# Seven-product LoRA layer: three products accumulate in one PSUM bank each, and the preparation is reordered

**Profiler page.** How to read it: one execution, slowest core, us unless ns; L and a number is a source line. 1 busy time by engine, 2 the same in 40 slices (tenths; PEclk the granted TensorE clock), 3 DMA queues, 4 the chain that set the end, 5 groups by cost and what they waited for, 6 DMA issues and landing times.

```text
span 731.2 us, 18772 instructions
## 1 busy us (share of the span) xinstructions
PE 722.1 (99%) x5828; PEld 719.3 (98%) x5828; DVE 584.1 (80%) x971; ACT 373.0 (51%) x624; POOL 107.6 (15%) x148
## 2 busy tenths in 40 slices
PE   8899999999999999999999999999999999999997
PEld 8799999999999999999999999999999999999997
DVE  2997787788788788778778878778877878877874
ACT  4755554455555445555445555445555544555541
POOL 1701111011111011111101111101111110111110
PEclk9999999999999999999999999999999999999999
DMA  9438678789877879977778987787987787897853
GB/s 284 105 80 178 143 171 173 164 175 189 157 172 166 159 165 194 184 151 166 162 163 182 186 162 159 169 162 167 195 162 168 162 157 165 194 186 145 168 161 117
DMA packets 227817, 121.92 MB, mean 167 GB/s; under 512 B 206931, under 2 KB 207444, under 8 KB 227798
## 3 DMA queue, kind: packets, MB, share of 16 engines
q0 software_dynamic: 18000, 65.54, 39.2%
q1 hardware_dynamic: 209794, 56.13, 38.9%
q10 hardware_dynamic: 4, 0.01, 0.0%
HBM read 88.09 MB, written 33.55 MB: 166 GB/s over the span
## 4 chain that ended last, share of the span: by engine, by line
PE 97%; DVE 2%; ACT 0%; issue 0%; POOL 0%; POOLq 0%
PE acc L677 31%; PE acc L684 30%; PE acc L681 29%; PE acc L713 4%; PE acc L773 1%; PE acc L794 1%; DVE W_lo L630 1%; PE acc L783 0%; PE acc L764 0%; ACT TA_hi L435 0%; DVE TA_hi L504 0%; DVE B_split L643 0%; DVE B_split L640 0%; DVE x_turned L475 0%; DVE out_sb L600 0%
## 5 line engine op out<-in xcount | busy, mean ns | idle before, releaser
L681 PE MATMUL acc<-W_lo,x_hi 128*128 128x256 f32 x1784 | 357.1, 282 | 0.0
L681 PEld LDWEIGHTS acc<-W_lo,x_hi 128*128 128x128 f32 x1784 | 295.7, 196 | 0.0
L677 PE MATMUL acc<-TA_hi,x_hi 128*128 128x256 f32 (+1 forms) x1024 | 220.0, 296 | 0.9 <-DVE W_lo L630 0.9
L684 PE MATMUL acc<-TA_hi,x_lo 128*128 128x256 f32 (+1 forms) x1024 | 213.5, 289 | 0.0
L397 ACT COPY held<-acc 128x512 f32<-128x512 f32 x127 | 74.6, 587 | 203.9 <-PE acc L684 203.9
L677 PEld LDWEIGHTS acc<-TA_hi,x_hi 128*128 128x128 f32 x1024 | 167.7, 195 | 1.3 <-DVE W_lo L630 1.3
L684 PEld LDWEIGHTS acc<-TA_hi,x_lo 128*128 128x128 f32 x1024 | 161.0, 196 | 0.0
L541 DVE TENSOR_TENSOR out_sb<-acc,held 128x512 f32<-128x512 f32 x126 | 86.7, 688 | 83.9 <-PE acc L713 43.9
L684 PE MATMUL acc<-TB_hi,x_lo 128*128 128x256 f32 x760 | 153.2, 283 | 0.0
L677 PE MATMUL acc<-TB_hi,x_hi 128*128 128x256 f32 x760 | 153.0, 283 | 0.0
L390 ACT ACTIVATE B_split<-B_raw 32x2048 fp32r<-32x2048 f32 x64 | 122.6, 1916 | 0.8
(11 more groups left out here) (66 smaller groups left out, 442.6 us busy)
## 6 DMA issues: line engine op xcount, KB each, us to landing
x_blk<-in_x SPq DMA_DIRECT2D x256, 128.0 KB, 5.8
out<-out_sb POOLq DMA_DIRECT2D x63, 512.0 KB, 3.7
out_sb<-in_x POOLq DMA_DIRECT2D x62, 512.0 KB, 6.2
A_raw<-in_L_cond_lora_As SPq DMA_DIRECT2D x128, 64.0 KB, 3.9
B_raw<-in_L_cond_lora_Bs SPq DMA_DIRECT2D x128, 64.0 KB, 2.1
W_lands<-in_L_cond_W SPq DMA_DIRECT2D x2, 1024.0 KB, 6.3
out_sb<-in_L_cond_W SPq DMA_DIRECT2D x1, 1024.0 KB, 6.3
held<-in_L_cond_W SPq DMA_DIRECT2D x1, 1024.0 KB, 8.7
```

Source lines behind the costliest of these rows:

```text
L677: pe.matmul(acc[:, 2 * at + n, 0:OQ + n * h_columns], left(x_hi, i, kt), columns(i, kt, n, h_columns), start=first and kt == 0, stop=False ...
L681: pe.matmul(acc[:, 2 * at + n, 0:OQ], left(x_hi, i, kt), W_lo[:, i, kt, OQ * n:OQ * (n + 1)], start=False, stop=False, skip_group_check=no ...
L684: last = pe.matmul(acc[:, 2 * at + n, 0:OQ + n * h_columns // 2], left(x_lo, i, kt), columns(i, kt, n, h_columns // 2), start=False, stop= ...
```

**Starting point.**

| what | value |
|---|---|
| time, median of 3 (range) | 734.03 us (733.66 to 734.5) |
| profiled execution: time, span | 733.03 us, 731.2 us |
| TensorE busy (matmul) | 722.1 us, 99% of the span |
| VectorE / ScalarE / GpSimd busy | 584.1 / 373.0 / 107.6 us |
| chain that ended last | PE 97%, DVE 2% |
| granted TensorE clock, mean | 1.0 of full speed |

**Reference program.**

```python
x + (einsum('bti,oi->bto', x, W) + b
     + einsum('btr,bro->bto', einsum('bti,bir->btr', x, lora_As[slot]), lora_Bs[slot]) * 2.0)
# x (128, 64, 1024), W (1024, 1024), b (1024), lora_As (32, 1024, 16), lora_Bs (32, 16, 1024),
# slot (128) of 0..23; all f32
```

**Modification.** S2_T2, S4_B22 and S3_T3 go to one bank with 512-column matmuls (S2_T2 and S3_T3 of the last window do not), and so do their low-rank products. A12_B21 accumulates onto A11_B11, and S3_T3 onto S2_T2. The output sums are formed in another order: VectorE has six operations a window where it had four, ScalarE two 512-column copies where it had four. B11 is loaded in two halves, B22 ahead of x, warm-up matmuls go from 18 to 11, and the bias operations of VectorE stand elsewhere.

```diff
-    WARM_UP = 18
+    WARM_UP = 11
...
+        A_BANK, Z_BANK, V_BANK, X_BANK, S_BANK = 0, 2, 4, 6, 7
+        BANK_OF = {A11_B11: A_BANK, A12_B21: A_BANK, S1_T1: Z_BANK, A22_T4: V_BANK,
+                   S2_T2: X_BANK, S3_T3: X_BANK, S4_B22: S_BANK}
...
# SyncE
-            load_W(B11)
+            load_W(B11, 2)
             load_W(B12)
+            load_W(B22)
             load_x_blocks(0)
             sp.dma_start(slots[:, :], slots_dram).then_inc(slots_loaded, 16)
-            load_W(B22)
             load_W(B21)
...
# ScalarE
+            def copy_p1(p):
+                act.wait_ge(product_done, p * PRODUCTS + A11_B11 + 1)
+                if reused(p):
+                    act.wait_ge(sum_done, (p - 1) * SUMS + C21_PART + 1)
+                else:
+                    act.wait_ge(W_set, AT[A22_T4, 1] + 1)
+                nc.scalar.copy(halves(held[:, P1_HELD]), two_banks(A_BANK)).then_inc(copied, 1)
+            def copy_h(p, i, n, g):
                 act.wait_ge(product_done, p * PRODUCTS + i + 1)
                 if reused(p):
                     act.wait_ge(h_rows_done, p * PER)
+                nc.scalar.copy(h_parts[:, n, g], acc[:, BANK_OF[i] + 1, OQ:OQ + 2 * RR]).then_inc(copied, 1)
+            def copy_c11(p):
+                act.wait_ge(lora_done, p * 4 + L11 + 1)
+                if reused(p):
+                    act.wait_ge(stored[0], p * 16)
+                else:
+                    act.wait_ge(W_set, AT[A22_T4, 1] + 1)
+                nc.scalar.copy(halves(out_sb[:, 0, 0:OH]), two_banks(A_BANK)).then_inc(c11_done, 1)
             def window(p, b):
                 x_high(S3_T3, p)
+                copy_p1(p)
                 B_high(p, 0)
+                copy_h(p, S1_T1, 1, 0)
+                if exists(p + 1):
+                    x_high(A11_B11, p + 1)
                 B_high(p, 2 * Q)
                 if exists(p + 1):
                     x_high(S1_T1, p + 1)
+                copy_h(p, A12_B21, 0, 0)
                 if exists(p + 1):
                     x_high(A12_B21, p + 1)
+                copy_h(p, A22_T4, 1, 1)
                 if exists(p + 1):
                     x_high(A22_T4, p + 1)
                     A_high(p + 1)
+                    x_high(S2_T2, p + 1)
+                if not is_last(p):
+                    copy_c11(p)
                 if exists(p + 1):
                     x_high(S4_B22, p + 1)
...
# ScalarE, preparation
+            W_high(S4_B22, 0)
             x_high(A11_B11, 0)
-            W_high(S4_B22, 0)
             W_high(S4_B22, 1)
...
# VectorE
+            def sum_g(p):
+                dve.wait_ge(copied, p * COPIES + P5_H_OUT + 1)
+                dve.wait_ge(product_done, p * PRODUCTS + S1_T1 + 1)
+                if reused(p):
+                    dve.wait_ge(sum_done, p * SUMS)
+                nc.vector.tensor_tensor(halves(held[:, G_HELD]), two_banks(Z_BANK), halves(held[:, P1_HELD]),
+                                        ALU.add).then_inc(sum_done, 1)
+            def part_12(p):
+                dve.wait_ge(product_done, p * PRODUCTS + S2_T2 + 1)
+                dve.wait_ge(sum_done, p * SUMS + G_SUM + 1)
+                if reused(p):
+                    dve.wait_ge(stored[0], p * 16)
+                nc.vector.tensor_tensor(out_sb[:, 0, OH:O], acc[:, X_BANK], held[:, G_HELD], ALU.add
+                                        ).then_inc(sum_done, 1)
+            def sum_12(p):
+                dve.wait_ge(product_done, p * PRODUCTS + S4_B22 + 1)
+                dve.wait_ge(lora_done, p * 4 + L12 + 1)
+                dve.wait_ge(sum_done, p * SUMS + C12_PART + 1)
+                nc.vector.tensor_tensor(out_sb[:, 0, OH:O], acc[:, S_BANK], out_sb[:, 0, OH:O], ALU.add
+                                        ).then_inc(sum_done, 1)
+            def part_21(p):
+                dve.wait_ge(product_done, p * PRODUCTS + S3_T3 + 1)
                 dve.wait_ge(copied, p * COPIES + P1_OUT + 1)
+                if reused(p):
+                    dve.wait_ge(stored[1], p * 16)
+                nc.vector.tensor_tensor(out_sb[:, 1, 0:OH], acc[:, X_BANK], held[:, P1_HELD], ALU.add
+                                        ).then_inc(sum_done, 1)
+            def sum_21(p):
                 dve.wait_ge(lora_done, p * 4 + L21 + 1)
+                dve.wait_ge(sum_done, p * SUMS + C21_PART + 1)
+                where = halves(out_sb[:, 1, 0:OH])
+                nc.vector.tensor_tensor(where, two_banks(V_BANK), where, ALU.add).then_inc(sum_done, 1)
+            def sum_22(p):
                 dve.wait_ge(lora_done, p * 4 + L22 + 1)
+                dve.wait_ge(sum_done, p * SUMS + G_SUM + 1)
+                nc.vector.tensor_tensor(out_sb[:, 1, OH:O], acc[:, X_BANK], held[:, G_HELD], ALU.add
+                                        ).then_inc(sum_done, 1)
...
# VectorE, a window
+                    part_21(p - 1)
+                    sum_21(p - 1)
                 x_low(S3_T3, p)
+                turn_x(p + 1)
                 if exists(p - 1):
-                    sum_22(p - 1, 1 - b)
-                if exists(p + 1):
-                    turn_x(p + 1)
+                    sum_22(p - 1)
                 B_low(p)
-                if exists(p + 1):
-                    sum_x(p + 1)
-                    A_difference(p + 1)
+                sum_g(p)
+                sum_x(p + 1)
+                A_difference(p + 1)
+                x_low(A11_B11, p + 1)
+                x_low(S1_T1, p + 1)
                 h_split(p)
-                if exists(p + 1):
-                    for i in (A11_B11, S1_T1, A12_B21, A22_T4):
-                        x_low(i, p + 1)
-                    A_low(p + 1)
-                    x_low(S2_T2, p + 1)
-                sum_11(p, b)
-                if exists(p + 1):
-                    x_low(S4_B22, p + 1)
-                sum_12(p, b)
+                part_12(p)
+                x_low(A12_B21, p + 1)
+                x_low(A22_T4, p + 1)
+                A_low(p + 1)
+                x_low(S2_T2, p + 1)
+                sum_12(p)
+                x_low(S4_B22, p + 1)
...
# VectorE, preparation
             W_low(A11_B11, 1)
-            W_low(S1_T1, 0)
-            turn_x(0, [0])
-            W_low(S1_T1, 1)
-            turn_x(0, [1])
             dve.wait_ge(bias_done, 1)
             nc.vector.scalar_tensor_tensor(B_split[BIAS, 1], B_split[BIAS, 0].bitcast(F32), bias_part[BIAS, 0:1],
                                            B_raw[BIAS, 0], ALU.mult, ALU.add).then_inc(bias_done, 1)
-            dve.wait_ge(bias_done, 2)
-            nc.vector.tensor_scalar(B_split[BIAS, 0], B_split[BIAS, 1].bitcast(F32), 1.0, None, ALU.mult
-                                    ).then_inc(bias_done, 1)
+            W_low(S1_T1, 0)
+            W_low(S1_T1, 1)
+            turn_x(0, [0])
             W_low(S4_B22, 0)
+            turn_x(0, [1])
             W_low(S4_B22, 1)
...
             W_low(A22_T4, 1)
+            dve.wait_ge(bias_done, 2)
+            nc.vector.tensor_scalar(B_split[BIAS, 0], B_split[BIAS, 1].bitcast(F32), 1.0, None, ALU.mult
+                                    ).then_inc(bias_done, 1)
...
# TensorE
+            def step(i, p, kt):
+                at = BANK_OF[i]
+                if i in TB_OF and not (is_last(p) and at == X_BANK):
+                    start = kt == 0 and i != S3_T3
+                    pe.matmul(acc[:, at], left(x_hi, i, kt), TB_hi[:, TB_OF[i], kt], start=start, stop=False,
+                              skip_group_check=True)
+                    pe.matmul(acc[:, at], left(x_hi, i, kt), W_lo[:, i, kt], start=False, stop=False,
+                              skip_group_check=True)
+                    return pe.matmul(acc[:, at], left(x_lo, i, kt), TB_hi[:, TB_OF[i], kt], start=False,
+                                     stop=kt == KH - 1, skip_group_check=True)
...
+                if at in (X_BANK, S_BANK):
+                    last = pe.matmul(acc[:, at], hT[:, n], B_split[:, n, OH * half:OH * (half + 1)],
+                                     start=False, stop=True, skip_group_check=True)
+                else:
+                    for q in range(2):
+                        first = OH * half + OQ * q
+                        last = pe.matmul(acc[:, at + q, 0:OQ], hT[:, n], B_split[:, n, first:first + OQ],
+                                         start=start, stop=True, skip_group_check=True)
...
# TensorE, a window
+                    pe.wait_ge(c11_done, p)
+                product(A11_B11, p)
+                if reused(p):
+                    pe.wait_ge(sum_done, (p - 1) * SUMS + C21_PART + 1)
+                    lora(p - 1, 1, 1, X_BANK)
+                product(S1_T1, p)
                 pe.wait_ge(copied, p * COPIES + P1_OUT + 1)
+                product(A12_B21, p)
+                if reused(p):
+                    pe.wait_ge(sum_done, (p - 1) * SUMS + C21_SUM + 1)
+                product(A22_T4, p)
+                if reused(p):
```

(208 more changed lines are left out.)

22 lines of the change are left out of this document (removed).

**Effect.** The kernel needs nearly the same time, 0.44% less.

The changed kernel takes 731.17 us (median of 6 runs, 728.14 to 733.15) against 734.07 us: a ratio of 0.9956, interval 0.9942 to 0.997. That is faster, but by 2.9 us where 16 were forecast, and outside the forecast range of 713.5 to 723.5.

What follows compares the result with a forecast made beforehand. TensorE's nearly idle-free stream was taken to set the end. 734.0 us less 15.5 (widened matmuls) less 2 (preparation) plus 1.5 (late h_split in window 0) gave 718.0 us, range 713.5 to 723.5.

Steps and rivals of the forecast that it cites:

- The direction: Whole kernel: the change makes it faster, chance 0.95; within 0.2% 0.01, slower 0.04.
- a stream on TensorE that nothing holds up: Whole kernel: TensorE holds 97% of the chain of waits, so a shorter stream is worth its full length without new waits.
- 13 ns for each pair of matmuls made one: TensorE in the windows: 38 pairs become single matmuls, saving 0.49 us a window, 15.5 us over the kernel.
- Two microseconds from the preparation: Preparation: the S4_B22 split no longer waits behind VectorE's bias operations and turns start earlier, saving 2 us.
- 1.5 us of waiting in window 0: Window 0: the second bias operation, now ahead on VectorE, makes h_split late, costing about 1.5 us.
- No wait in the steady windows: Steady windows: h_split ends at 15.9 us, low-rank products want it at 16.4, so half a microsecond is left.

**Why the prediction was wrong.**

The direction was right, and so was the picture of a stream on TensorE that nothing holds up; the size of the main term was not.

**The step that failed: 13 ns for each pair of matmuls made one.** The forecast was 0.49 us a window, 38 such pairs, from a pair of 256 columns at 0.24 us and a matmul of 512 columns at 0.227 us. The second number was read in the preparation, where the weights (the negated identity) lie side by side. In the windows the weights are every second element of x's parts, and there a matmul of 512 columns takes 0.234 us. So the widened stretch shrank by 0.21 us, the four products beside it grew by 0.07, and a window fell from 21.65 to 21.51 us: 30 windows gave 4.2 us where about 15 were forecast. That the weights are strided is the main cause of the small gain, and it is shown: with nothing changed but weights read as neighbouring elements (which mixes the rows, so the outputs are not those wanted), the changed kernel took 720.5 us and 21.19 us a window, and the same edit of the kernel before left it at 733.9 us (ratio 0.9996, 0.9987 to 1.0006) and 21.65 us. With neighbouring weights the widening is worth 21.65 - 21.19 = 0.46 us, nearly the forecast 0.49; with the strided ones, undoing it alone gave 21.64 us, so it is worth 0.13. In these kernels a stride of the weights costs nothing behind 256 columns and about 6 ns behind 512. Alternating S2_T2 between two banks left the widened stretch at 9.12 us against 9.13, so the bank is not the reason. How the stride comes to cost this is not shown: neighbouring weights shorten a weight load by 6 to 7 ns in either kernel (195 to 188 ns with 512 columns, 196 to 190 with pairs of 256), but only the first gained by it. The 0.07 us of the other products is not explained either.

The Trainium skill, page "TensorE: Matmul & The Clock Gate", section "Step-by-step: what each phase is for", says that the next weights load through a port of their own while a matmul runs. By that their layout should not show as long as the load is hidden. The pairs of 256 columns agree, 0.24 us with either layout; the matmuls of 512 do not, 0.234 against 0.228 us, and the weight load itself was 195 against 188 ns. The Trainium skill, page "SBUF — State Buffer", section "Door 1: The DMA port swizzle", holds accesses to be at full bandwidth when each line of 16 bytes is hit at least twice. A stride of two f32 does that and would be free by it; here it was not, and the measurement decides.

**Two microseconds from the preparation: wrong.** Moving the bias operations, loading B11 in halves and B22 ahead of x was forecast to start window 0 earlier. It started 0.6 us later, at 34.59 us. The wait behind the bias operations did go, as forecast. But x's blocks, now behind B22, let ScalarE wait 2.1 us for a sum of them ahead of a split of W, and B21, issued at 16.38 us, let TensorE wait 1.7 us. With the whole preparation put back the kernel took 730.2 us, ratio 0.9955 (0.9943 to 0.9968), against 0.9956 (0.9942 to 0.997) with the new one: no difference clear of noise. The 0.6 us themselves do not show that the order is worse. The pace of TensorE's first matmuls doubled at 7.2 us in this execution and at 4.6 in that of before; when the kernel before ran with only its weights read side by side, and so with the old preparation, it doubled at 7.6 us and window 0 started at 35.43 us, later than with the new one.

**1.5 us of waiting in window 0: right in kind, too large.** The second bias operation, now ahead of window 0 on VectorE, was forecast to make h_split late by so much. TensorE waited 0.8 us for h_split there. With the whole old preparation put back it still waited 0.3 us, so 0.5 us go with the new preparation; that the rest comes from the operations now ahead of h_split is likely, not shown.

**No wait in the steady windows: right.** h_split began 12.8 us after a window's start and ended at 15.8, where 12.9 and 15.9 were forecast. The low-rank products were to find h_split done, and did. VectorE's added sums cost nothing: with the new sums and banks but matmuls of 256 columns a window took 21.64 us, against 21.65 before.

**Not foreseen:** the end of the kernel, from the start of the last window, took 27.0 instead of 26.1 us. The last output sum begins 22.1 us in, in both kernels, and the packets of the last stores end at 24.9 us in both. But GpSimd's store, issued 20.1 and 20.2 us in, landed after 2.9 us before and after 3.7 now, and the closing drain of GpSimd, 2.7 us long, starts only then and ends last in both traces. Why that store lands later was not tried; in the other runs with the new windows the end took 26.4 to 26.9 us. GpSimd's store in the DMA view, its last number the time from issue to landing, before and after:

```profile
out<-out_sb POOLq DMA_DIRECT2D x1, 512.0 KB, 2.9
out<-out_sb POOLq DMA_DIRECT2D x1, 512.0 KB, 3.7
```

**What to carry to other kernels.**

Price a wider matmul by one with the same stationary operand, its stride included, not by the same shape elsewhere in the kernel. Before widening matmuls, make the weights neighbours: here that turned 2.9 us into 13.4, and a layout that costs nothing today can cost once something around it changes. That gain of 13.4 us was measured on mixed rows only; writing x's parts that way would need another form of its turn, whose cost was not measured.

**What the runs showed of the hardware.**

What strided weights cost depended on the width of the matmuls: 0.24 us a pair of 256 columns with either layout, 0.234 against 0.228 us for one of 512. The four products of 256 columns beside them took 12.38 us in the changed kernel, and 12.29 to 12.31 us before it, with neighbouring weights, with the widening undone, and with the banks of one wide product alternating: 0.07 us that no run here explains.

TensorE's granted clock can fall within the preparation. In the run with x's load put back it was 0.66 on average from 30 to 40 us (half, 1.2 GHz, from 32.3 to 39.1 us), after waits of 2.4 and 2.0 us. In the run with the widening alone undone, whose preparation is that of the change, it was 0.83 from 20 to 30 us (half from 23.2 to 26.6), after the wait of 2.2 us for B21. The runs of the changed kernel lie between 728.14 and 733.15 us, wider than the 733.66 to 734.5 of before; their mean granted clock was 1.0 in the fastest and 0.994 in the slowest, as low as in the run with x's load put back.
